# An attention step in another order: two attends in the next step, the copy of the maxima between exponentials, its two rows issued on two queues

**Profile.** The page is one execution under the profiler, slowest core; times in us unless marked ns, Lnnn a source line. Parts: engine busy times, 40 slices in busy tenths (PEclk is TensorE's granted clock), DMA queues, the critical chain, the costliest instruction groups (busy, mean ns, idle before and its releaser), DMA issues.

```text
span 779.3 us, 14106 instructions
## 1 busy us (share of the span) xinstructions
PE 601.7 (77%) x4506; PEld 431.7 (55%) x4506; DVE 474.0 (61%) x1215; ACT 327.5 (42%) x669; POOL 282.2 (36%) x370
## 2 busy tenths in 40 slices
PE   3539999995578899786529999833789999746997
PEld 2516676663455566564416666622556656525776
DVE  5858888876967777572663333328777776451322
ACT  2114444442315565454115555523166655523342
POOL 1333565654132343234025777642324333410000
PEclk9559999998779999898559999975999999956999
DMA  7951111112234556600101111232333322004552
GB/s 251 361 176 28 39 45 39 45 38 76 64 99 114 137 147 148 200 4 28 28 13 38 51 49 52 48 102 70 77 79 87 88 72 57 3 0 130 153 145 60
DMA packets 65413, 67.06 MB, mean 86 GB/s; under 512 B 9208, under 2 KB 55392, under 8 KB 63392
## 3 DMA queue, kind: packets, MB, share of 16 engines
q1 hardware_dynamic: 55104, 53.58, 24.3%
q0 software_dynamic: 4992, 10.23, 4.9%
q10 hardware_dynamic: 5248, 2.36, 1.2%
HBM read 51.02 MB, written 14.60 MB: 84 GB/s over the span
## 4 chain that ended last, share of the span: by engine, by line
PE 58%; DVE 13%; DMA 8%; ACT 7%; issue 5%; POOL 4%; SPq 3%; ACTq 1%; POOLq 0%; DVEq 0%; PEldq 0%
PE bank L1346 13%; PE bank L1366 8%; PE bank L1434 5%; PE bank L1452 5%; DMA qp<-mT 4%; ACT arena L669 4%; PE bank L1616 4%; PE bank L1355 4%; PE bank L1625 4%; PE bank L1463 3%; PE bank L1437 2%; PE bank L1481 2%; DVE arena L1077 2%; DVE hn L824 2%; DMA arena<-y_dram 1%
## 5 line engine op out<-in xcount | busy, mean ns | idle before, releaser
L1077 DVE TENSOR_REDUCE arena<-bank 128x2 f32<-128x512 f32 (+1 forms) x192 | 127.2, 687 | 44.4 <-PE bank L1437 44.1
L537 POOL TENSOR_SCALAR_AFFINE_SELECT arena<-arena 128x512 f32<-128x512 f32 x128 | 78.2, 634 | 167.9 <-ACT arena L669 167.9
L669 ACT ACTIVATE arena<-bank 128x512 f32<-128x512 f32 x192 | 99.7, 600 | 62.0 <-PE bank L1452 61.9
L1434 PE MATMUL bank<-kp,qp 128*128 128x256 bf16 (+1 forms) x512 | 75.7, 251 | 6.9 <-DVE hn L1056 3.3
L1346 PE MATMUL bank<-arena,kp 128*128 x156 | 76.8, 615 | 2.0 <-issue 1.4
L1452 PE MATMUL bank<-qp,kp 128*128 128x256 bf16 (+1 forms) x512 | 58.4, 254 | 20.8 <-DMA qp<-mT 16.3
L967 DVE TENSOR_TENSOR arena<-bank,side 128x512 f32<-128x512 f32 x39 | 27.0, 692 | 62.3 <-PE bank L1346 62.3
L1452 PEld LDWEIGHTS bank<-qp,kp 128*128 128x128 bf16 x512 | 42.1, 100 | 39.0 <-DMA qp<-mT 22.0
L1283 PE MATMUL bank<-ident,hn 128*128 128x128 f32 x80 | 19.6, 394 | 53.0 <-DVE hn L824 47.9
L1437 PE MATMUL bank<-mask_q,ident_bf 128*128 128x256 bf16 (+1 forms) x192 | 60.3, 314 | 0.0
L493 POOL DMA_INDIRECT y_dram<-kp,sidx x39 | 38.4, 985 | 50.1 <-DVE kp L982 50.1
(11 more groups left out here) (214 smaller groups left out, 1225.5 us busy)
## 6 DMA issues: line engine op xcount, KB each, us to landing
arena<-in_e_w SPq DMA_DIRECT2D x32, 256.0 KB, 2.8
qk_dram<-arena SPq DMA_DIRECT2D x48, 128.0 KB, 1.8
wide<-b_dram SPq DMA_DIRECT2D x1, 4096.0 KB, 11.9
wide<-in_e_w SPq DMA_DIRECT2D x16, 256.0 KB, 6.3
qp<-qk_dram SPq DMA_DIRECT2D x16, 192.0 KB
kp<-qk_dram SPq DMA_DIRECT2D x16, 192.0 KB
arena<-in_W1a SPq DMA_DIRECT2D x8, 256.0 KB, 7.1
arena<-in_W1b SPq DMA_DIRECT2D x8, 256.0 KB, 7.0
```

What stands on the lines that cost most here:

```text
L537: pool.affine_select(out=v, in_=v, compare_op=ALU.is_ge, fill=0.0, base=0, pattern=[[0, HG], [1, P]], channel_multiplier=-1).then_inc(s.cu ...
L669: act.activation(prob[:, gr % 2, t * BLK:(t + 1) * BLK], bank[4 + t][:], ACT.Exp, scale=ATT_SCALE).then_inc(s.exp, 1)
L1077: dve.tensor_reduce(mmax[:, int(u >= 4), h:h + n], bank[2 + u % 2][:].rearrange("p (h k) -> p h k", h=n), AX.X, ALU.max).then_inc(s.red, 1)
L1434: pe.matmul(dst[:, j * keys:(j + 1) * keys], qp[:, r, h + t * P:h + (t + 1) * P], kp[:, r, h:h + keys], start=(j == 0), stop=False, skip_g ...
```

**Old kernel.**

- time, median of 3 executions: 783.6 us (779.21 to 787.01)
- profiled execution: time, span: 781.05 us, 779.3 us
- TensorE busy (PE): 601.7 us, 77%
- VectorE busy (DVE): 474.0 us, 61%
- ScalarE busy (ACT): 327.5 us, 42%
- GpSimd busy (POOL): 282.2 us, 36%
- granted TensorE clock, mean: 0.882
- chain that ended last: PE, DVE, DMA, ACT: 58%, 13%, 8%, 7%
- of it the DMA of the maxima rows (`qp<-mT`): 4%

**Computes.**

```python
def _attn(x, wq, wk, wv, wo, bq, bk, bv, bo):
    ...                                   # q, k, v: (8, 16 heads, 256, 8)
    att = jnp.einsum('bhqd,bhkd->bhqk', q, k) * hd ** (-0.5)
    att = jnp.where(causal, att, -jnp.inf)
    att = jax.nn.softmax(att, axis=-1)
    y = jnp.einsum('bhqk,bhkd->bhqd', att, v).transpose(0, 2, 1, 3).reshape(Bb, T, C)
    return y @ wo + bo
for l in range(L):
    x = x + _attn(_ln(x, ln1_w[l], ln1_b[l]), ...)
    ...
```

**Patch.** On TensorE the attends of groups 2 and 3 move behind the next step's projection, group 3 behind two more units of scores. One unit of scores moves ahead of the output projection. On VectorE the last two reductions and the negation of the maxima stand ahead of the residual. On ScalarE the copy of the maxima stands between the first and the other two exponentials of group 3, and the copy of the attended values of groups 2 and 3 moves into the next step, between the two parts of the projection's copy. The first row of the maxima is issued by SyncE, the second by ScalarE.

```diff
 # SyncE
+                def maxima_high(b):
+                    sp.wait_ge(s.mT, l * PER["mT"] + b + 1)
+                    to = qp[MROW:MROW + MROWS, b % RING, :].rearrange("r (h t) -> r h t", h=H)
+                    sp.dma_start(to[0:1], mT[0:H, :]).then_inc(s.m_ld, 16)
+
                 queries_keys(0, 0)
                 queries_keys(1, 1)
+                maxima_high(0)
                 for b in range(B - 2):
...
+                    maxima_high(b + 1)
+                maxima_high(B - 1)
 # ScalarE
-                def exps(b, gr):
-                    for t in range(3):
+                def exps(b, gr, ts=range(3)):
+                    for t in ts:
...
-                    for n in range(MROWS):
-                        act.dma_start(to[n:n + 1], mT[n * H:(n + 1) * H, :]).then_inc(s.m_ld, 16)
+                    act.dma_start(to[1:2], mT[H:2 * H, :]).then_inc(s.m_ld, 16)
 
                 def step(b, k, more_a, more_b):
                     if more_a:
                         part(b + 2, (k + 2) % RING, 0)
+                    if b:
+                        attended(b - 1, 1)
+                    if more_a:
                         part(b + 2, (k + 2) % RING, 1)
                     exps(b, 0)
                     exps(b, 1)
                     exps(b, 2)
                     normal_T(b + 1)
                     attended(b, 0)
-                    exps(b, 3)
+                    exps(b, 3, [0])
                     if more_b:
                         maxima_T(b + 1)
-                    attended(b, 1)
+                    exps(b, 3, [1, 2])
+                    if not more_b:
+                        attended(b, 1)
 # VectorE
                     normalize(b + 1)
                     if more_b:
-                        for u in range(6, 10):
+                        for u in range(6, SUNITS):
                             reduce(b + 1, u)
+                        minus_max(b + 1)
                     residual(b + 1)
-                    if more_b:
-                        reduce(b + 1, 10)
-                        reduce(b + 1, 11)
-                        minus_max(b + 1)
 # TensorE
                     if late:
+                        attend(b - 1, (k - 1) % RING, NG - 2)
+                    maxima_scores(0, 1)
+                    if late:
                         attend(b - 1, (k - 1) % RING, NG - 1)
-                    maxima_scores(0, 1)
                     scores_T(b, r, 0)
...
-                    maxima_scores(9)
+                    maxima_scores(9, 10)
                     output(b + 1)
-                    maxima_scores(10, 11)
+                    maxima_scores(11)
                     scores_T(b, r, 3)
-                    attend(b, r, 2)
                     if more_b:
                         maxima_T(b + 1)
                     else:
-                        attend(b, r, 3)
+                        attend(b, r, NG - 2)
+                        attend(b, r, NG - 1)
```

**Predicted.** The prediction took TensorE to bound the attention steps, busy 77% of the span. Middle-step losses, last-boundary gains and a row behind bulk weights summed to near zero, about +1.4 us, giving 785 us, within 774 to 796.

**Effect.** New time over old: 1.0064, so slower.

The changed kernel takes 788.34 us (median of 20, 785.43 to 791.33); the kernel before takes 783.63 us on the same chip (median of 20, 779.21 to 787.01). The ratio is 1.0064, with a 95% interval of 1.0047 to 1.0081: 0.6% slower, a small loss, but outside the noise.

What follows compares the result with a forecast made beforehand.

Steps and rivals of the forecast that it cites:

- the same: Whole kernel: time class given a chance of 0.5, against 0.2 for faster and 0.3 for slower.
- The gain: TensorE's 16.3 us wait for maxima rows: two queues and a filling attend start first transposed scores some 0.4 us sooner.
- The exponentials of the next step later by 0.2 to 0.45 us: ScalarE: group 3's later attend and its copy between the projection's parts delay the next step's exponentials 0.2 to 0.45 us.
- A loss of 2 to 4.5 us over ten middle steps: Middle steps: later exponentials free the banks the next score groups need later, losing 2 to 4.5 us over ten steps.
- The four last boundaries gain 0.7 us each, 3 us together: Last boundaries, which have no projection: each gains perhaps 0.7 us, 3 us together.
- TensorE's idle time ahead of the transpose, 0.5 to 0.9 us: TensorE before the maxima transpose: with the attend ahead of it gone, it idles 0.5 to 0.9 us longer for VectorE.
- A row behind bulk weights, 1 to 2 us: SyncE queue: a maxima row behind bulk weights gives 1 to 2 us back.
- The forecast's way to a clearly slower kernel: Layer 0: SyncE's row queues behind expert weights, a microsecond or two late in six steps, 795 us; slower had chance 0.3.
- The sum: Whole kernel: gains and losses come to near zero, about +1.4 us.

**Why the prediction was right in its range and sign, and wrong in one of its terms.**

The forecast was 785 us, within 774 to 796, "the same" as the likeliest class. The kernel took 788.34 us against 783.63 before, a ratio of 1.0064. The forecast had this sign, as ScalarE's order was to eat what the maxima rows gave back. Below, a boundary is the time from the transpose of the maxima to the next step's first transposed scores; a middle step, from one such transpose to the next, is one of the five in each layer that hold a projection and a late attend. Step and boundary lengths are of single profiled executions.

*The main cause.* The loss comes from two places in ScalarE's program order. First, the copy of the attended values stands ahead of the next step's exponentials. It stood there before too, but TensorE's list now has the attend that it waits for behind the projection, another attend and two units of scores: it starts 3.05 us behind the transpose of the maxima even where it waits for nothing, instead of 1.27. Second, the copy of the maxima, which waits for that transpose, stands ahead of the last two exponentials of group 3, so that GpSimd's cut and the attend of group 3 come later still (3.2 us). With the exponentials put back together alone, the ratio to the kernel before fell from 1.0064 to 0.9987; with the copy of the attended values moved behind the next step's first exponentials alone, to 0.9955; with both, to 0.9913 (777.5 us). With the attend of group 2 put back ahead of the transpose on TensorE it stayed at 1.0050. The two act in different places. The copy costs the middle steps: 15.0 to 15.2 us in layer 1 with it, 14.60 with it moved, whether the exponentials are split or not. The split costs the last boundaries: 4.0 to 4.7 us with it, 3.1 to 3.35 without. The reordering of VectorE's list was in all these kernels and was not run alone.

*The gain.* The forecast said that the rows' wait of 16.3 us would shrink, by the shorter issue and by an attend that fills it, and that the first transposed scores could start 0.4 us sooner. The wait shrank to 6.1 us. The scores started sooner only where a row had been late: at the boundary that the forecast was read from, 4.21 us behind the transpose instead of 4.34; at three of layer 1's five middle boundaries, where no row had been late before, 4.02 us instead of 3.24. There the attend fills no wait, it comes on top.

*The exponentials of the next step later by 0.2 to 0.45 us.* Right in mechanism: at the boundary it was read from, they start 5.18 us behind the transpose of the maxima instead of 4.77, 0.41 us more. At those three boundaries of layer 1 it is 0.55 to 0.58 us (5.16 to 5.19 instead of 4.61).

*A loss of 2 to 4.5 us over ten middle steps.* Mis-sized: from the first transpose of the maxima to the seventh, layer 0 took 97.6 us before and 97.5 after, and layer 1 91.1 and 92.1, so 0.9 us together. In layer 1 the three steps that had had no late row before grew by 0.32 to 0.34 us each; the two that had waited for one (15.23 and 15.29 us a step before) lost that wait and came out at 15.20 and 15.19.

*The four last boundaries gain 0.7 us each, 3 us together.* This step failed, in sign. It counted only the landing of the rows there, and forgot that the late attend has to wait for the exponentials and the cut that the same change delays. These boundaries grew from 3.2 us to 4.0 in layer 0 and to 4.5 and 4.7 in layer 1; from the seventh transpose to the last group of transposed scores, the two layers lost 0.9 and 1.75 us, 2.6 us together. That is the greater part of the 3.5 us that the attention lost.

*TensorE's idle time ahead of the transpose, 0.5 to 0.9 us.* It came, about 0.57 us ahead of every transpose but each layer's first. The forecast read a wait there already in the kernel before; that 0.29 us was the weight load's, while the matmuls of the attend ahead of it still ran. The idle costs nothing that the runs show: filled again with the attend of group 2, it moved to the attend of group 3, whose wait for the cut grew from 9.6 to 19.6 us, and the time didn't change.

*A row behind bulk weights, 1 to 2 us.* The forecast took this for a row issued on SyncE's queue behind bulk loads, and no row of the kernel before gave the size. At the boundary with the bias load of 2048 KB, the time from the transpose to the transposed scores was 7.08 us before and 7.81 after, 0.7 us more; the rows came late there on ScalarE's queue too, as TensorE waited 3.96 us for them before and 3.72 after. With both of ScalarE's items moved as above it was 7.60 us, and 7.14 with both rows on ScalarE's queue besides. The three other kernels with a row on SyncE's queue took 8.2 to 9.3 us there. That is 0.5 to 2.3 us more, in single executions. The forecast's way to a clearly slower kernel, a row late behind expert weights in six steps, did not come: layer 0's other four middle boundaries took 18.20 us in all before and 18.34 after.

*The sum.* By the middles of its terms the forecast adds up to 3.25 - 3 + 1.5 = 1.75 us; it says 1.4. In the profiled executions the middle steps lost 0.9 us, the late row at the bias load among it, where the forecast had 3.25 + 1.5 = 4.75, and the last boundaries lost 2.6 us, where it had a gain of 3: together 3.5 us in the attention, beside 4.7 us between the medians. Where the other 1.2 us lie is open. So the errors, 3.85 us too much and 5.6 us too little, partly cancelled, and with a range of 22 us the hit owes much to luck.

On the second queue, the Trainium skill (Trainium Kernel Development and Optimization, section Key Constraints) says that issuing from several engines saves only the sequencer's issue time. The trace agrees where no row lands late: the two issues took 1.15 us in a row on ScalarE and 0.56 us side by side, and three of the four last boundaries differ by 0.29 to 0.31 us (3.38 against 3.08 at the last) between one queue and two. The fourth, with a late row, differs by 1.19 us (4.42 against 3.23); whether the second queue prevents such rows is not shown.

**What to carry to other kernels.**

When an engine's list is reordered to start one result earlier, write down what waits behind the item that was moved forward, and follow that to the next step. Here a copy of 0.6 us, left ahead of the next step's exponentials while the attend that it waits for moved later, cost each middle step 0.4 to 0.6 us; two exponentials of 0.5 us each, delayed behind a copy that waits for another engine, cost 0.8 to 0.9 us at the last boundaries. A filler costs its own time wherever there is no wait to fill. An idle gap on the busiest engine is worth filling only if the chain that ends behind it gets shorter: here a trial that filled it only moved the gap, so the limit was elsewhere. Look at the boundaries without the usual filler work (the last steps) on their own: a delay that the projection hides in a middle step stands open there.

**What the runs showed that had not been expected.**

Where no row lands late, the layer without bulk loads repeats its steps to within 0.03 us in one execution (15.19 to 15.22 us in the changed kernel, 14.60 us five times over in two others), so a change of ScalarE's order reads off the step length at once, while whole executions of one kernel scatter by 6 to 10 us (779.2 to 787.0 in 20 executions before, 780.0 to 790.1 in 27 others). TensorE's granted clock in stages that the diff leaves alone is a source of such differences; how much of the scatter it makes is not shown. In the routing behind layer 0's attention, the same eight small matmuls took 0.96 us before and 1.71 us after:

```profile
372.67 0.96 PE L1291 MATMUL bank<-gate_sb,hT 128*128 128x8 f32 x8
```

```profile
375.59 1.71 PE L1300 MATMUL bank<-gate_sb,hT 128*128 128x8 f32 x8
```

The granted clock was 1.00 of full speed around them before (372.6 to 373.8 us; 2.4 GHz) and 0.50 after (375.5 to 377.4 us; 1.2 GHz).
